# Edge weights of a graph attention layer: PSUM for the message product, SBUF for the sums, and later logits

**Profile.** How to read it: one execution, slowest core, us unless ns; L and a number is a source line. 1 busy time by engine, 2 the same in 40 slices (tenths; PEclk the granted TensorE clock), 3 DMA queues, 4 the chain that set the end, 5 groups by cost and what they waited for, 6 DMA issues and landing times.

```text
span 3384.5 us, 71235 instructions
## 1 busy us (share of the span) xinstructions
PE 2864.5 (85%) x20469; PEld 2342.3 (69%) x20470; DVE 2228.6 (66%) x5634; ACT 1388.4 (41%) x3848; POOL 2299.4 (68%) x2230
## 2 busy tenths in 40 slices
PE   4467777877888988988889888888875999999999
PEld 2345555555767776767667766667663899999998
DVE  4256666666666666666666666666655677777776
ACT  2121211112333333333333333333332777777776
POOL 1047777777777777777777777777775665555662
PEclk8678999998999999999999999999997999999999
DMA  4444444443343333333333333333332101111010
GB/s 142 130 132 138 124 111 131 127 111 103 106 109 107 108 107 109 106 108 106 108 108 107 108 107 108 107 108 106 106 102 72 33 27 35 36 36 36 28 33 21
DMA packets 177163, 317.14 MB, mean 94 GB/s; under 512 B 37592, under 2 KB 121624, under 8 KB 177113
## 3 DMA queue, kind: packets, MB, share of 16 engines
q0 software_dynamic: 82848, 229.85, 25.1%
q1 hardware_dynamic: 81405, 73.75, 7.4%
q10 hardware_dynamic: 12860, 12.90, 1.3%
HBM read 284.27 MB, written 32.10 MB: 93 GB/s over the span
## 4 chain that ended last, share of the span: by engine, by line
PE 26%; POOL 24%; issue 19%; DMA 17%; DVE 8%; ACT 3%; SPq 1%; DVEq 1%; POOLq 0%; ACTq 0%
POOL G L562 23%; DMA G<-feat_d,idx 13%; PE bank L1582 8%; PE bank L1768 7%; PE bank L1790 4%; DMA xn_d<-xn 2%; PE bank L1676 2%; DVE hs L1395 2%; DVE acc L1079 2%; ACT hs L865 1%; ACT hid L865 1%; PE bank L1541 1%; SPq L395 1%; DMA blk_d<-tpi 1%; PE bank L1759 1%
## 5 line engine op out<-in xcount | busy, mean ns | idle before, releaser
L562 POOL DMA_INDIRECT G<-feat_d,idx x1712 | 1851.3, 1081 | 530.5 <-issue 469.6
L1582 PE MATMUL bank<-G,S 128*125 128x260 f32 x3424 | 967.4, 415 | 239.1 <-DVE acc L1079 233.3
L1582 PEld LDWEIGHTS bank<-G,S 128*125 128x125 f32 x3424 | 617.0, 196 | 510.9 <-DVE acc L1079 374.4
L1106 DVE TENSOR_TENSOR G<-G 128x1024 f32<-128x1024 f32 x428 | 522.1, 1220 | 31.3 <-ACT G L694 22.6
L694 ACT ACTIVATE G<-arg 128x16 f32<-128x16 f32 x428 | 92.4, 216 | 1014.0 <-DVE arg L1099 1013.1
L1093 DVE TENSOR_TENSOR arg<-G,bank 128x16 f32<-128x16 f32 x428 | 73.1, 171 | 630.0 <-DMA G<-feat_d,idx 627.9
L686 ACT ACTIVATE ST<-bank 125x512 bf16<-125x512 f32 x428 | 253.8, 593 | 488.0 <-PE bank L1541 488.0
L1079 DVE TENSOR_TENSOR acc<-bank,acc 125x260 f32 x858 | 365.3, 426 | 62.7 <-issue 21.5
L1395 DVE TENSOR_TENSOR hs<-hid,hs 128x500 fp32r<-128x500 f32 x300 | 246.7, 828 | 186.9 <-ACT hs L865 183.9
L1541 PE MATMUL bank<-ident,S 128*125 128x128 f32 x1712 | 310.3, 306 | 6.2 <-DVE S L1065 6.2
L1554 PEld LDWEIGHTS bank<-nodep,ST 125*128 125x128 bf16 x5136 | 219.1, 97 | 128.2 <-issue 62.6
(11 more groups left out here) (218 smaller groups left out, 4596.2 us busy)
## 6 DMA issues: line engine op xcount, KB each, us to landing
G<-feat_d,idx POOLq DMA_INDIRECT x1712
xm<-xT_d SPq DMA_DIRECT2D x100, 125.0 KB
feat_d<-fe ACTq DMA_DIRECT2D x10, 634.8 KB
xin<-in_x SPq DMA_DIRECT2D x10, 625.0 KB
xn_d<-xn SPq DMA_DIRECT2D x10, 625.0 KB
xT_d<-xT ACTq DMA_DIRECT2D x10, 625.0 KB, 8.7
xr<-xn_d SPq DMA_DIRECT2D x50, 125.0 KB
base_d<-ob SPq DMA_DIRECT2D x50, 125.0 KB
```

What stands on the lines that cost most here:

```text
L562: pool.indirect_dma_start(G[:, j, :], None, feat_d, bass.IndirectOffsetOnAxis(ap=idx[:, j:j + 1], axis=0)).then_inc(s_g[bt], 16)
L1106: dve.tensor_tensor(features, features, slots[:, :, D:ROW].unsqueeze(3).to_broadcast([128, BATCH, H, HD]), ALU.mult).then_inc(s_msg, 1)
L1582: done = pe.matmul(bank[2 + q][0:P, 0:ROW], S[:, bt, j, :], G[:, bt * BATCH + j, :], start=(u == 0), stop=(u == PAIR - 1))
```

**Timings so far.**

| what | value |
|---|---|
| time, median of three runs | 3379.98 us (3379.28 to 3380.63) |
| span of the profiled execution | 3384.5 us |
| PE busy | 2864.5 us (85%) |
| DVE busy | 2228.6 us (66%) |
| ACT busy | 1388.4 us (41%) |
| POOL busy | 2299.4 us (68%) |
| gathers, first and last start | 210.7 us and 2582.1 us |

**Task.**

```python
feat = (h @ W).reshape(N, H, D)                 # N = 6250, H = 4, D = 64
el = jnp.einsum('nhd,hd->nh', feat, attn_l)
er = jnp.einsum('nhd,hd->nh', feat, attn_r)
e = jax.nn.leaky_relu(el[src] + er[dst], NEG_SLOPE)
emax = jax.ops.segment_max(e, dst, num_segments=N)
ex = jnp.exp(e - emax[dst])
denom = jax.ops.segment_sum(ex, dst, num_segments=N)
alpha = ex / denom[dst]
msg = feat[src] * alpha[..., None]
rst = jax.ops.segment_sum(msg, dst, num_segments=N)
```

**Change tried.** ScalarE takes the exponential of the same arguments twice: once into 16 columns of `bank[1]` in PSUM, once into `G` as before. The message product reads its weights from PSUM; the sums still read them from `G`, after a semaphore of their own. Since `bank[1]` also receives the logits, TensorE starts the logits of the next batch only when the product has been made, where it used to start them once the arguments were read. The arguments have two buffers in turn.

```diff
-        arg = sb("arg", [128, 3, BATCH, H], fp32, edge)
+        arg = sb("arg", [128, 4, BATCH, H], fp32, edge)
...
+        weights = bank[1][:, BATCH * 2 * H:BATCH * 3 * H].rearrange("p (j h) -> p j h", j=BATCH)
...
             def edge_weights(n, bt):
                 act.wait_ge(s_arg, n + 1)
-                act.activation(G[:, bt * BATCH:(bt + 1) * BATCH, D:ROW], arg[:, 2, :, :], ACT.Exp
-                               ).then_inc(s_w, 1)
+                act.activation(weights, arg[:, 2 + bt % 2, :, :], ACT.Exp).then_inc(s_w, 1)
+                act.activation(G[:, bt * BATCH:(bt + 1) * BATCH, D:ROW], arg[:, 2 + bt % 2, :, :], ACT.Exp
+                               ).then_inc(s_wd, 1)
...
-                dve.tensor_tensor(arg[:, 2, :, :], arg[:, 1, :, :], er[:, :, H:2 * H], ALU.subtract
+                dve.tensor_tensor(arg[:, 2 + bt % 2, :, :], arg[:, 1, :, :], er[:, :, H:2 * H], ALU.subtract
                                   ).then_inc(s_arg, 1)
...
                 dve.tensor_tensor(features, features,
-                                  slots[:, :, D:ROW].unsqueeze(3).to_broadcast([128, BATCH, H, HD]), ALU.mult
+                                  weights.unsqueeze(3).to_broadcast([128, BATCH, H, HD]), ALU.mult
                                   ).then_inc(s_msg, 1)
...
-                    pe.wait_ge(s_arg, n + 1)
+                    pe.wait_ge(s_msg, n + 1)
                     logits(n + 1, (bt + 1) % 2, at_nodes)
...
-                pe.wait_ge(s_msg, n + 1)
+                if last and bt + 1 == BODY:
+                    pe.wait_ge(s_msg, n + 1)
+                pe.wait_ge(s_wd, n + 1)
```

More of the change, by code:

```diff
@@ L286, in gps_layer @@
         s_w = sem("s_w")
+        s_wd = sem("s_wd")
         s_msg = sem("s_msg")
```

**After the run.** The kernel now needs 4.0% less time.

The changed kernel took 3247.03 us, the median of 4 runs (3244.29 to 3249.86), against 3380.18 us before (4 runs). The ratio is 0.9604, with a 95% interval of 0.9592 to 0.9616: 4.0% faster, 133 us.

The account below looks back on a forecast made before the run. The prediction took GpSimd's gathers as the pace, 5.56 us per batch, with TensorE near 5.2 us limiting the gain. It expected 5.25 us per batch, 0.3 us x 428 = 130 us gained: 3250 us, range 3185 to 3330 us.

Parts of the forecast that it names:

- The pace: Edge stage: GpSimd sets the pace, four gathers at 1.39 us each make the batch period of 5.56 us.
- The holding off: VectorE operations with two SBUF operands hold GpSimd off: a gather takes 1.57 us inside the product, 0.95 inside the addition.
- The share of the delay: Gathers: the product's share of the delay goes; one-hots and a few mixer operations keep two SBUF operands but are shorter.
- ceiling of 0.54 us per batch: Edge stage without any delay: 5.02 us per batch, so at most 0.54 us x 428 = 231 us gained.
- What takes the rest back: TensorE, 4.90 us of work plus gaps, about 5.2 us per batch, keeps part of the ceiling from coming.
- The 0.3 us of gaps: TensorE's issue gaps per batch, by estimate, on top of 4.90 us of work: about 5.2 us.
- The later logits: TensorE: logits after the product take some idle time, but the product mostly ends about when the last sums do.
- the second exponential: On ScalarE: it lies beside the product; no cost was given for it.

**Why the total was right and some of its steps were not.**

**Main cause of the outcome.** GpSimd issues the gathers of the edges back to back and sets the pace of the edge stage. A gather that starts while VectorE runs an operation with two operands in SBUF is held until that operation ends, unless that end is only about 0.1 us away. The change puts one operand of the longest such operation, the 1.22 us message product, into PSUM, and gathers that start inside it are no longer held: in 600 us of the trace 86 of 86 were held before and 0 of 84 after. The 1712 gathers took 1851.3 us before and 1712.9 us after, a difference of 138.4 us, against a span shorter by 136.6 us. With the product's operand put back into SBUF, and all else of the change kept, the kernel took 3390.08 us, 0.5% more than the kernel before on that chip.

The Trainium skill, "SBUF — State Buffer", section "Who interferes with whom", states that a DVE instruction with two SBUF inputs contends with a GpSimd instruction that reads SBUF, since its second input comes through the shared read interface. The trace agrees for gathers that take their row numbers from `idx` in SBUF: 1.57 us for one inside the old product, 0.94 us for one inside the new.

**The pace.** The prediction took GpSimd for the pace, from 4 x (1.085 + 0.305) = 5.56 us per batch and equal gaps. That held: 763 gathers in 1000 us are 5.24 us per batch after, and 4 x (1.008 + 0.305) is 5.25, with the gaps unchanged.

**The holding off.** It was read from two gathers, one held by the product and one not held by an addition that reads PSUM. Right, and the test with the operand put back shows it.

**The share of the delay (not worked out).** The prediction had a ceiling of 0.54 us per batch, 231 us, if no gather were held any more. It set the one-hots, which keep two SBUF operands, aside as shorter, gave them no time, and never split the ceiling. The trace before could have given the split: the product held gathers for 0.308 us per batch, the one-hots for 0.227 us and a few mixer operations for 0.027 us. Only the first part goes: 0.308 x 428 = 132 us, beside 133 us measured.

**What takes the rest back (wrong).** The prediction cut the ceiling to 130 us because TensorE, with 4.90 us of work and some 0.3 us of gaps per batch, would become the pace at about 5.2 us. This step failed, and that the total came out right was luck: another limit stood at nearly the same place. After the change TensorE was busy 95% of the time from 780 to 2320 us, but from 780 us on GpSimd never waited for it. With the one-hots replaced by an operation of about the same length and one SBUF operand, the kernel took 3159.34 us, a batch 5.01 us, with TensorE busy 97.9% of the time from 1000 to 2000 us. The rest was taken by the one-hots (0.217 us per batch after the change).

The 0.3 us of gaps had no row behind it, and the trace of the kernel before speaks against it (PE, PEld, DVE, ACT, POOL, then clock, DMA share, GB/s):

```profile
1000.00:2000.00 1000.00, 889.73 (x6479) 704.80 (x6478) 681.79 (x1711) 363.43 (x1050) 780.62 (x721) 0.98 0.39 107
```

TensorE was busy 889.73 us there and waited 102.1 us for VectorE's additions ahead of its sums, which leaves 8.2 us for every other gap, 0.05 us per batch. By these rows TensorE's own limit lay at about 4.95 us per batch (4.90 + 0.05, an estimate), below the 5.24 us that the gathers took; the kernel with the one-hots replaced did run at 5.01 us.

**The later logits (mis-sized).** The prediction's sum counted nothing for the logits that wait for the product, since the product mostly ended about when TensorE was through with its sums. With this wait alone put into the kernel before, the time rose by 0.65% (0.48 to 0.81%), 22 us: TensorE waited 62.8 us in 1000 us for the product, VectorE waited 61.3 us for the later sums, and the gathers took 1101 ns instead of 1085. With the second exponential and the second buffer on top the cost was 0.52% (0.35 to 0.69%), so these two cost nothing that shows, as forecast. What the wait costs inside the changed kernel wasn't tried. Its trace has five gaps of GpSimd longer than the usual 0.305 us, 4.0 us in all, where the kernel before has none.

**What to carry to other kernels.**

When GpSimd issues indirect transfers back to back, look at their single durations and not at the mean. Here 1113 of the 1712 took about 0.95 us before the change and the other 599 anything from 0.97 to 1.99 us; the VectorE operation that ends a fixed time before each long one tells who holds it off, and summing the excess by that operation tells what freeing each is worth. Moving one of two SBUF operands to PSUM frees the gathers even though VectorE gets no faster; here the one-hots are the next in line, worth another 79 us by the trial without them (0.937 against 0.9604 of the time of the kernel before). An engine that is busy 95% is not the pace as long as another never waits for it.

**What the runs showed of the hardware.**

- Only the first part of a gather can be held. A held one ends 0.82 us after the operation that held it, and the next long operation of VectorE doesn't touch it again. In the kernel before, a gather that began at 1515.44 us ended at 1516.89 us, 0.82 us after the end of the one-hots, while the product with two SBUF operands ran from 1516.15 us on. The 105 gathers there that began 0.05 to 0.30 us ahead of one-hots were none of them held, and none of those one-hots took longer.
- The holding goes both ways, but a gather holds VectorE for a moment only. In the changed kernel 52 of the 425 one-hot operations that the trace has singly took 0.70 to 0.75 us instead of 0.68. Next to each of the 52 a gather had started, from 0.01 us ahead of it to 0.05 us behind it, and that gather kept its 0.95 us:

```profile
1501.90 0.75 DVE L1069 TENSOR_TENSOR S<-iota,dstt 128x500 f32<-128x500 f32 x1
1501.94 0.94 POOL L565 DMA_INDIRECT G<-feat_d,idx  x1 [0.30 <-issue]
```

A gather that started a little later, as at 1506.92 us behind one-hots from 1506.87 us, was held and took 1.44 us. The Trainium skill, "SBUF — State Buffer", section "SBUF: two separate sides", says that whichever of the two starts first gets the port pair for its whole instruction and the other fully blocks. Here both directions are seen, but the gather costs the one-hots at most 0.07 us and not its own 0.95 us; the measurement decides for this kind of transfer.
- A reduction with one SBUF input, 666 ns long, never held a gather, though 114 of them came to the point 0.13 us after their start while it ran (1000 to 1600 us, the kernel with this reduction in the place of the one-hots).
- The share of engines in the chain that ended last can mislead. These are its lines before and after:

```profile
PE 26%; POOL 24%; issue 19%; DMA 17%; DVE 8%; ACT 3%; SPq 1%; DVEq 1%; POOLq 0%; ACTq 0%
```

```profile
PE 43%; POOL 18%; issue 14%; DMA 11%; DVE 9%; ACT 3%; SPq 1%; DVEq 1%; POOLq 0%; ACTq 0%
```

TensorE's share rises from 26% to 43% and looks like a new pace, while the gaps of GpSimd, 0.305 us each in both from 1000 to 2000 us, say that it isn't. With several engines nearly full the chain passes through whichever released last.
- The granted clock of TensorE, from 1000 to 2000 us, was 0.98 of 2.4 GHz before (889.7 us busy) and after (956.0), 0.94 in both kernels with the product in SBUF and the later logits (936.0 and 934.4), and 1.00 with the one-hots replaced (978.8). So it doesn't go by the busy time alone: the kernel before was less busy than those at 0.94. What else sets it was not tried.
